# Two VectorE operations per scan level over alternating blocks, in a five-block transformer kernel on eight cores, with every engine's order written anew

## The chip, the cores and the metric

The kernel runs on all 8 cores of one Trainium2 chip, as one program without communication between the cores. The input has four sequences of 512 tokens with 128 features. Two cores share a sequence: both compute all 512 tokens up to the spiking attention, and each finishes its own 256. The metric is the device time in microseconds (us) of the slowest core; 0.2% of it, 0.42 us, is about what a measurement of this kernel can tell from no change.

## What is computed

Six residual blocks follow one another, each with a layer norm in front where the reference has one. This is the reference cut to the parts that the change is near:

```
x = x + 0.5 * ffn0(layernorm(x))      # 8 experts of 176, the two best gate scores
x = x + gla(layernorm(x))             # gated linear attention, the scan
x = x + 0.5 * ffn0(layernorm(x))
x = x + 0.5 * ffn1(layernorm(x))      # 8 experts of 512, the two best gate scores
x = x + spikes(x)                     # attention of thresholded q, k, v
x = x + 0.5 * ffn1(layernorm(x))

# gla:
v, q, lg = split(u @ W_in.T);  q = silu(q);  f = sigmoid(lg);  k = 1 - f
S = f[..., None] * S + k[..., None] * v[..., None, :]     # one token after another
o = q @ S;   o = o * sigmoid(u @ W_g1.T @ W_g2.T)
return layernorm(o, ln_w) @ W_out.T
```

All inputs and outputs are float32. Most matrix products are made of three fp32r products of high and low parts (hi*hi, lo*hi, hi*lo).

## The kernel before

The 512 tokens lie in two chunks of 256 (`HALVES`, `W = 256`), with features on the 128 partitions where a product needs it. The work is cut into parts (`norm`, `route`, `up0`, `spread0`, `down0`, `end0`, `scan`, `score`, `up1`, `down1`, `sum1`, `fire`, `look`, and the splits of weights `split0`, `split1`, `turn`), each with an instance number and steps. Four texts, `TENSOR_ORDER`, `SCALAR_ORDER`, `VECTOR_ORDER` and `GPSIMD_ORDER`, say in which order each engine runs the steps: `down0.1:2-5` is steps 2 to 5 of the down product of the second call. Nothing moves while it runs. Each engine works through its own text, and waits on semaphores where a step needs another engine's result.

- Calls 0.0 and 0.1 are the first feed-forward on chunks 0 and 1, 0.2 and 0.3 the second, 1.0 and 1.1 the large one, 1.2 the last on the core's own 256 tokens. For a pair of hidden tiles PE makes `up0` (12 products), ACT the silu `s_buf` (L1053), DVE the product `hid` (L1059) and its gated form `h_buf` (L1092), ACT the high part `h_hi` (L1098), POOL or DVE the low part `h_lo` (L1107), and PE `down0` (6 products). In the large calls DVE makes `h_hi` (L1195), DVE or POOL `h_lo` (L1205), and `sum1` turns a result (PE L1240) and adds it (DVE L1252).
- The scan of a chunk (`scan.0`, `scan.1`) is done in levels. Blocks of h = 1, 2, 4, ... 64 tokens are paired; in level h the even block gives k times its decay to its end, the odd block q times its decay from its start, and PE multiplies the two. All of it lies in rows of the tile `gw`, 256 elements wide: `gq`, `gF` (decay of q), `gR` (decay of k), `gk`, and two outputs `gX0` and `gX1` used in turn. Per level 1 to 6, DVE runs four operations of 128 elements: `k side` (L768), `q side` (L776), `decay k` (L779), `decay q` (L783). `decay q` waits for `decay k`, since it overwrites what that one reads, and the next `k side` waits on both a DVE count and the product two levels back. Level 0 has `q side 0` (L773) and one decay (L783). `decayed k` (L787), `decayed q` (L791), the state (L797, L803), the gate (L809) and the norm follow. `score` copies each level's product under a mask into `scores_sum` (L836). The norm of the next chunk or block (`norm.3`: L482, L435, L437 on DVE, the power on POOL L441, `xn` L488, transposes on PE L515, L523 on ACT, `xT_lo` L492) follows its input at once.
- `idle` steps are fillers: PE multiplies a tile of zeros, `idle_rows`, five times (three in `idle.5`). In the scans there are nine groups of five, each behind a step of the scan on DVE (the list `IDLE`). 179 filler products run in the whole kernel.
- `fire` makes the q, k, v spikes of a chunk: bias (L875), stats (L881), moments (L885), the power on POOL (L864), scaling (L891) and six comparisons (L900).
- SP issues every large load, in one fixed sequence; its order is not touched.

## Time and profile before

| | us |
|---|---|
| median of 3 runs | 210.83 (210.76 to 211.0) |
| the profiled execution's own time | 211.37 |
| its span on core 0, the slowest | 209.6 |
| spans of the other cores | 205.9 to 208.7 |
| PE busy | 194.7 (93%) |
| DVE busy | 167.5 (80%) |
| ACT busy | 108.2 (52%) |
| POOL busy | 100.5 (48%) |

The profiled execution took 0.54 us longer than the median. A busy PE counts fillers too. Four kinds of answers are used: the page of the slowest core, the chain of work that ended last, tables of busy time by stretch, and lists of instructions in order of time, whose bracket at a row's end gives the idle time before the instruction and what ended it.

### The profile page before, as it was taken

To read this page: it belongs to the slowest core of one execution; us is meant where nothing else is said; L and a number is where in the kernel's file an instruction comes from. 1 tells how busy PE (TensorE), PEld (TensorE's weight loads), DVE (VectorE), ACT (ScalarE), POOL (GpSimd) and SP (SyncE) were. 2 spreads that over 40 slices of the span, in tenths; PEclk is the share of its full clock that TensorE was granted. 3 is DMA by queue.
4 is the path that set the end of the run, shared out by engine and by line. 5 is a ranking of instruction groups with operands and counts; after the bars stand their busy time and mean duration, and the time that the engine had idled before them with its cause. 6 is when DMAs were issued, how large, how long until landed. Compare 5 with 4: busy or idle time off the path is not lost.

```text
span 209.6 us, 4437 instructions; the slowest of 8 cores (205.9 to 209.6 us)
## 1 busy us (share of the span) xinstructions
PE 194.7 (93%) x1536; PEld 181.4 (87%) x1536; DVE 167.5 (80%) x520; ACT 108.2 (52%) x267; POOL 100.5 (48%) x108
## 2 busy tenths in 40 slices
PE   7979999997899999999999999999985859999992
PEld 5879998896699898999999999999974647999991
DVE  3778878799859899988769989899887856389872
ACT  2387767751351283765578566665641000477460
POOL 7308898951511108999765553353461202044520
PEclk9999999999769999999999999999999975999998
DMA  5999231210020003030000000000000000000000
...
DMA packets 5240, 9.25 MB, mean 44 GB/s; under 512 B 698, under 2 KB 1850, under 8 KB 5218
## 3 DMA queue, kind: packets, MB, share of 16 engines
...
q8 instruction: 12, 0.20, 0.4%
...
q14 instruction: 10, 0.08, 0.1%
...
## 4 chain that ended last, share of the span: by engine, by line
PE 65%; DVE 8%; issue 2%; POOL 1%; ACT 0%; DVEq 0%; ACTq 0%
PE bank L399 60%; PE bank L1240 3%; PE bank L515 1%; POOL arstd L864 1%; DVE x L1252 1%; DVE astats L881 1%; DVE gw L875 1%; DVE scores_sum L836 1%; DVE spk L900 1%; DVE stats L482 1%; DVE gw L768 1%; DVE x_own L1252 0%; ACT y_buf L1230 0%; DVE gw L776 0%; DVE gw L779 0%
## 5 line engine op out<-in xcount | busy, mean ns | idle before, releaser
L399 PE MATMUL bank<-xT_hi,w_hi 128*128 128x256 f32 x184 | 54.7, 297 | 1.3 <-DVE hid L1059 1.1
L399 PE MATMUL bank<-xT_lo,w_hi 128*128 128x256 f32 x184 | 51.9, 282 | 0.0
L399 PE MATMUL bank<-xT_hi,w_lo 128*128 128x256 f32 x184 | 51.6, 280 | 0.0
L1183 ACT ACTIVATE hid<-bank,cols 128x256 f32<-128x256 f32 x96 | 38.9, 474 | 20.0 <-PE bank L399 19.2
L1205 POOL TENSOR_TENSOR h_lo<-hid,h_hi 128x512 fp32r<-128x512 f32 x21 | 28.0, 1335 | 39.9 <-DVE h_hi L1195 39.9
L399 PE MATMUL bank<-h_hi,w_hi 128*128 128x256 f32 x140 | 41.6, 297 | 1.7 <-POOL h_lo L1107 1.7
L399 PE MATMUL bank<-h_lo,w_hi 128*128 128x256 f32 x140 | 39.5, 282 | 0.0
L399 PE MATMUL bank<-h_hi,w_lo 128*128 128x256 f32 x140 | 39.3, 281 | 0.0
L399 PEld LDWEIGHTS bank<-xT_hi,w_hi 128*128 128x128 f32 x184 | 34.7, 189 | 3.2 <-issue 1.8
L399 PEld LDWEIGHTS bank<-xT_hi,w_lo 128*128 128x128 f32 x184 | 34.7, 189 | 0.2 <-issue 0.2
L399 PEld LDWEIGHTS bank<-xT_lo,w_hi 128*128 128x128 f32 x184 | 34.6, 188 | 0.1
L1195 DVE CAST h_hi<-hid 128x512 fp32r<-128x512 f32 x48 | 25.2, 533 | 7.3 <-PE bank L399 4.2
L399 PE MATMUL bank<-idle_rows 128*128 128x256 bf16 x179 | 27.8, 314 | 1.9 <-POOL idle_rows L1447 1.1
L399 PEld LDWEIGHTS bank<-h_hi,w_hi 128*128 128x128 f32 x140 | 26.4, 188 | 2.4 <-POOL h_lo L1107 1.6
L1107 POOL TENSOR_TENSOR h_lo<-h_buf,h_hi 128x512 fp32r<-128x512 f32 (+1 forms) x21 | 25.3, 1211 | 6.4 <-ACT h_hi L1098 6.2
L399 PEld LDWEIGHTS bank<-h_hi,w_lo 128*128 128x128 f32 x140 | 26.4, 189 | 0.0
L399 PEld LDWEIGHTS bank<-h_lo,w_hi 128*128 128x128 f32 x140 | 26.4, 188 | 0.0
L399 PEld LDWEIGHTS bank<-idle_rows 128*128 128x128 bf16 x179 | 19.2, 113 | 7.1 <-POOL idle_rows L1447 1.1
L1295 POOL TENSOR_TENSOR w_lo<-raw,w_hi 128x256 fp32r<-128x256 f32 x32 | 23.7, 760 | 2.0 <-ACT w_hi L1287 2.0
L1053 ACT ACTIVATE s_buf<-bank 128x256 f32<-128x256 f32 x44 | 16.4, 380 | 14.0 <-PE bank L399 13.9
L1205 DVE TENSOR_TENSOR h_lo<-hid,h_hi 128x512 fp32r<-128x512 f32 x27 | 20.7, 767 | 0.5
L1059 DVE TENSOR_TENSOR hid<-bank,s_buf 128x256 f32<-128x256 f32 x44 | 18.0, 417 | 2.8 <-ACT s_buf L1053 2.4
(173 smaller groups left out, 345.3 us busy)
## 6 DMA issues: line engine op xcount, KB each, us to landing
...
```

The costliest lines, as they stand in the source:

```text
L399: return nc.tensor.matmul(dst, lhsT, rhs, start=start, stop=stop)
L482: nc.vector.bn_stats(stats[:, c, t, :], src[:, t, :]).then_inc(done, 1)
L515: last = nc.tensor.transpose(side(c)[:, cut(t)], rows_[t], ident)
L768: nc.vector.tensor_tensor(xe, ke, re, ALU.mult).then_inc(v, 1)
L1053: nc.scalar.activation(s_buf[:, n % 2, :], half_of(UP[n % 2], 0), ACT.Silu).then_inc(f_silu, 1)
L1059: nc.vector.tensor_tensor(half_of(hid[:, G % 4, :], t % 2), half_of(UP[n % 2], 1), s_buf[:, n % 2, :], ALU.mult).then_inc(f_hp, 1)
L1107: engine.tensor_tensor(h_lo[:, G % RING, 0:w], h_buf[:, G % 2, 0:w], h_hi[:, G % RING, 0:w].bitcast(F32), ALU.subtract).then_inc(done, 1)
L1183: nc.scalar.activation(half_of(hid[:, G % 4, :], k), half_of(UP[G % 2], k), ACT.Silu, bias=cols[:, t:t + 1]).then_inc(m_silu, 1)
L1195: nc.vector.tensor_copy(h_hi[:, G % RING, :], hid[:, G % 4, :]).then_inc(m_hi, 1)
L1205: engine.tensor_tensor(h_lo[:, G % RING, :], hid[:, G % 4, :], h_hi[:, G % RING, :].bitcast(F32), ALU.subtract).then_inc(done, 1)
L1240: last = nc.tensor.transpose(half_of(SPREAD, 0)[:, cut(t)], y_buf[:, X % 2, cut(t)], ident)
L1295: nc.gpsimd.tensor_tensor(flat(w1_lo, low, low + w), raw1[:, k % W1_RING, part * w * P:(part + 1) * w * P], flat(w1_hi, low, low + w).bitc ...
```

## The change

In the tile `gw` the rows change places: `gk` in row 0, `gq` in row 1, `gR` in row 2, `gF` in row 3. Then one operand can run over the even blocks of one row and the odd blocks of the next. For each level 1 to 6, `sides` replaces `k side` and `q side`, and `decays` replaces `decay k` and `decay q`: two operations of 256 elements for four of 128. `decays` works in place, and takes each block's factor from the last element of the neighbouring block in `gF`. The name `decay q 0` becomes `decay 0`. The wait between the two decays is gone; `sides` waits for the `decays` of the level before and for the product two levels back, and the product of a level waits for its `sides`. The nine filler groups stay, and are named after the new steps.

All four orders are new, from the first step to the last. The rows that the prediction speaks of are shown below; the diff here is cut to the code and to one line of `VECTOR_ORDER`.

```diff
-SCAN_STEPS_V = ["q side 0", "decay q 0", *[f"{what} {n}" for n in range(1, LV)
-                                           for what in ("k side", "q side", "decay k", "decay q")],
+SCAN_STEPS_V = ["q side 0", "decay 0", *[f"{what} {n}" for n in range(1, LV) for what in ("sides", "decays")],
                 "decayed k", "decayed q", "state", "gated", "stats", "moments", "add"]
...
-IDLE = [[(0, "k side 5"), (0, "decayed q"), (0, "gated"), (0, "add"), (1, "q side 0"), (1, "k side 2"), (1, "k side 4"),
-         (1, "k side 5"), (1, "k side 6")],
+IDLE = [[(0, "sides 5"), (0, "decayed q"), (0, "gated"), (0, "add"), (1, "q side 0"), (1, "sides 2"), (1, "sides 4"),
+         (1, "sides 5"), (1, "sides 6")],
...
-    down1.1:22 sum1.1:5 down1.1:23-24 sum1.1:6 fire.0:8 sum1.1:7 norm.9:0-2 fire.1:0-8 own.0:1 look.0:0-8 norm.10:0-3
...
+    sum1.1:3 down1.1:20-21 sum1.1:4 down1.1:22-24 sum1.1:5 fire.0:6-7 sum1.1:6-7 norm.9:0-2 fire.0:8 fire.1:0-8
...
-            rows_ = [gw[:, c, n, :] for n in range(11)]
+            rows_ = [gw[:, c, n, :] for n in (1, 3, 2, 0, 4, 5, 6, 7, 8, 9, 10)]
...
+        def alternating(two_rows, h):
+
+            partitions, (row, _), _ = two_rows.ap
+            return bass.AP(two_rows.tensor, two_rows.offset, [partitions, [2 * h, W // (2 * h)], [row + h, 2], [1, h]])
+
+        def last_of_other(row, h):
+
+            partitions, _ = row.ap
+            return bass.AP(row.tensor, row.offset + 2 * h - 1, [partitions, [2 * h, W // (2 * h)], [-h, 2], [0, h]])
...
-                pe.wait_ge(v, SCAN_V[c][f"q side {lv}"])
+                pe.wait_ge(v, SCAN_V[c][f"sides {lv}" if lv else "q side 0"])
...
+            elif what == "sides":
+
                 h = LEVELS[lv]
...
+                if lv == 1:
+                    dve.wait_ge(s, SCAN_S["decay"])
+                    dve.wait_ge(v, V["decay 0"])
                 else:
+                    dve.wait_ge(v, V[f"decays {lv - 1}"])
+                    dve.wait_ge(pt, SCAN_T.index(f"level {lv - 2}") + 1)
+                nc.vector.tensor_tensor([gX0, gX1][lv % 2].rearrange("p (s two h) -> p s two h", two=2, h=h),
+                                        alternating(gw[:, c, 0:2, :], h), alternating(gw[:, c, 2:4, :], h),
+                                        ALU.mult).then_inc(v, 1)
+            elif what == "decays":
+
+                h = LEVELS[lv]
+                both = alternating(gw[:, c, 2:4, :], h)
+                nc.vector.tensor_tensor(both, both, last_of_other(gF, h), ALU.mult).then_inc(v, 1)
```

The first place is DVE in `scan.0`, from the copy of level 1's product on; `gw` rows are the scan's own operations. Before:

```order
L836 COPY_PREDICATED scores_sum<-mask,bank 128x256
L783 TENSOR_TENSOR gw<-gw 128x32x4
L768 TENSOR_TENSOR gw<-gw 128x16x8
L836 COPY_PREDICATED scores_sum<-mask,bank 128x256
L776 TENSOR_TENSOR gw<-gw 128x16x8
L779 TENSOR_TENSOR gw<-gw 128x16x8
L783 TENSOR_TENSOR gw<-gw 128x16x8
L768 TENSOR_TENSOR gw<-gw 128x8x16
L776 TENSOR_TENSOR gw<-gw 128x8x16
L779 TENSOR_TENSOR gw<-gw 128x8x16
L783 TENSOR_TENSOR gw<-gw 128x8x16
```

and now, from the same place:

```order
L840 COPY_PREDICATED scores_sum<-mask,bank 128x256 x2
L780 TENSOR_TENSOR gw<-gw 128x256
L787 TENSOR_TENSOR gw<-gw 128x16x2x8
L780 TENSOR_TENSOR gw<-gw 128x256
L787 TENSOR_TENSOR gw<-gw 128x8x2x16
L780 TENSOR_TENSOR gw<-gw 128x256
L1141 SCALAR_TENSOR_TENSOR x<-bank,x 128x256
```

Two rows (L780, L787) stand for each level that had four.

The second place is PE where `scan.0` begins. The products of `xT` with `wt` are q (and then the forget gate), with which the scan starts; those of `xT` with `w` are `up0`, those of `h` with `w` are `down0`, `gT,spread` is the gate's product. Before, ahead of q:

```order
L399 MATMUL bank<-gT,spread 128x256 x2
L399 MATMUL bank<-h_hi,w_hi 128x256
L399 MATMUL bank<-h_hi,w_lo 128x256
L399 MATMUL bank<-h_lo,w_hi 128x256
L399 MATMUL bank<-h_hi,w_hi 128x256
L399 MATMUL bank<-h_hi,w_lo 128x256
L399 MATMUL bank<-h_lo,w_hi 128x256
L399 MATMUL bank<-xT_hi,wt_hi 128x256
```

and now:

```order
L398 MATMUL bank<-xT_hi,w_hi 128x256
L398 MATMUL bank<-xT_hi,w_lo 128x256
L398 MATMUL bank<-xT_lo,w_hi 128x256
L398 MATMUL bank<-xT_hi,wt_hi 128x256
L398 MATMUL bank<-xT_hi,wt_lo 128x256
```

The gate's product and a `down0` pair stood between the last `up0` and q; now q follows `up0` at once, and one `up0` fewer has run by then.

The third place is DVE at the end of call 1.1, before the spikes of chunk 1. `spk` are the six comparisons of chunk 0, `x<-bank,gate_of,x` adds an expert's result, L482 to L492 (now L488 to L498) are the norm, and the first `gw<-bank,rstd,rows` begins the spikes of chunk 1. Before:

```order
L1252 SCALAR_TENSOR_TENSOR x<-bank,gate_of,x 128x128 x2
L900 SCALAR_TENSOR_TENSOR spk<-rows,arstd,gw 128x128 x6
L1252 SCALAR_TENSOR_TENSOR x<-bank,gate_of,x 128x128 x2
L482 BN_STATS stats<-x 128x6 x2
L435 BN_AGGR mom<-stats 128x2 x2
L437 TENSOR_SCALAR mom<-mom 128x2
L492 TENSOR_TENSOR xT_lo<-bank,xT_hi 128x256
L875 SCALAR_TENSOR_TENSOR gw<-bank,rstd,rows 128x384
```

and now:

```order
L895 TENSOR_TENSOR gw<-gw,rows 128x384 x2
L1256 SCALAR_TENSOR_TENSOR x<-bank,gate_of,x 128x128 x4
L488 BN_STATS stats<-x 128x6 x2
L441 BN_AGGR mom<-stats 128x2 x2
L443 TENSOR_SCALAR mom<-mom 128x2
L498 TENSOR_TENSOR xT_lo<-bank,xT_hi 128x256
L904 SCALAR_TENSOR_TENSOR spk<-rows,arstd,gw 128x128 x6
L879 SCALAR_TENSOR_TENSOR gw<-bank,rstd,rows 128x384
```

The six comparisons stood between the last two results of call 1.1; now they stand between the norm's low part and the first operation of the next chunk's spikes.

## Rows read from the trace of the kernel before

**Rows 1.** The cores: span and mean granted clock.

```profile
core 0: 209.6 us, clock 0.964
core 1: 208.7 us, clock 0.965
```

**Rows 2.** Core 0 by stretch: length, busy time (instructions) per engine, PEclk, DMA, GB/s.

```profile
40.00:56.00 16.00, 13.84 (x117) 12.48 (x116) 14.16 (x46) 6.78 (x19) 6.73 (x8) 0.96 0.06 18
56.00:62.00 6.00, 6.00 (x32) 6.00 (x31) 3.82 (x13) 2.92 (x9) 2.50 (x4) 0.54 0.24 89
62.00:80.00 18.00, 18.00 (x159) 16.41 (x157) 16.13 (x67) 6.58 (x18) 2.89 (x5) 1.00 0.01 2
80.00:138.00 58.00, 57.86 (x483) 56.94 (x482) 50.21 (x145) 37.36 (x94) 38.78 (x40) 1.00 0.08 19
...
154.00:173.00 19.00, 12.96 (x95) 9.86 (x94) 14.34 (x52) 2.55 (x6) 4.53 (x4) 0.94 0.01 1
```

**Rows 3.** PE on core 0 in order of time: start, us, instruction, idle before it.

```profile
49.11 0.39 PE L399 MATMUL bank<-h_hi,w_hi 128*128 128x256 f32 x1 [1.26 <-POOL h_lo L1107]
...
55.70 0.69 PE L515 MATMUL bank<-consts,xn 128*128 128x128 f32 x2 [0.59 <-DVE xn L488]
...
61.55 0.39 PE L704 MATMUL bank<-consts,gw 128*128 128x128 f32 x2
```

**Rows 4.** DVE on core 0 in order of time, scan.0.

```profile
41.12 0.69 DVE L1092 TENSOR_TENSOR h_buf<-bank,hid 128x512 f32<-128x512 f32 x1 [1.50 <-PE bank L399]
41.73 0.70 DVE L773 TENSOR_TENSOR gw<-gw 128x256 f32<-128x256 f32 x1
...
44.54 0.67 DVE L783 TENSOR_TENSOR gw<-gw 128x128 f32<-128x128 f32 x1
...
45.53 1.36 DVE L779 TENSOR_TENSOR gw<-gw 128x128 f32<-128x128 f32 x1
...
49.44 0.29 DVE L783 TENSOR_TENSOR gw<-gw 128x128 f32<-128x128 f32 x1
...
49.85 0.28 DVE L776 TENSOR_TENSOR gw<-gw 128x128 f32<-128x128 f32 x1
50.05 0.28 DVE L779 TENSOR_TENSOR gw<-gw 128x128 f32<-128x128 f32 x1
50.37 0.29 DVE L783 TENSOR_TENSOR gw<-gw 128x128 f32<-128x128 f32 x1
...
53.45 0.42 DVE L787 TENSOR_TENSOR gw<-gw 128x256 f32<-128x256 f32 x1
53.78 0.24 DVE L435 BATCH_NORM_AGGREGATE mom<-stats 128x2 f32<-128x6 f32 x2
```

**Rows 5.** One line's instructions, L768 on DVE: count, ns min/median/max, first and last start.

```profile
L768 DVE TENSOR_TENSOR gw<-gw x12: 278/284/292, 42.7 to 69.8; 128x128 f32<-128x128 f32 x12
```

**Rows 6.** POOL on core 0 in order of time, scan.0.

```profile
43.77 1.28 POOL L1107 TENSOR_TENSOR h_lo<-h_buf,h_hi 128x512 fp32r<-128x512 f32 x1 [1.64 <-ACT h_hi L1098]
45.42 1.32 POOL L1107 TENSOR_TENSOR h_lo<-h_buf,h_hi 128x512 fp32r<-128x512 f32 x1 [0.37 <-ACT h_hi L1098]
```

**Rows 7.** PE on core 7 in order of time, the same instructions as in rows 3.

```profile
55.48 0.44 PE L515 MATMUL bank<-consts,xn 128*128 128x128 f32 x2 [0.73 <-DVE xn L488]
59.47 0.41 PE L704 MATMUL bank<-consts,gw 128*128 128x128 f32 x2
```

**Rows 8.** DVE on core 0 in order of time, end of call 1.1.

```profile
157.46 1.65 DVE L900 SCALAR_TENSOR_TENSOR spk<-rows,arstd,gw 128x128 bf16<-128x128 f32 x6
...
161.04 0.43 DVE L492 TENSOR_TENSOR xT_lo<-bank,xT_hi 128x256 fp32r<-128x256 f32 x1
162.42 0.62 DVE L875 SCALAR_TENSOR_TENSOR gw<-bank,rstd,rows 128x384 f32<-128x384 f32 x1 [0.96 <-PE bank L399]
```

**Rows 9.** Core 0 in order of time, the first products.

```profile
10.66 0.64 ACT L1053 ACTIVATE s_buf<-bank 128x256 f32<-128x256 f32 x2
11.05 0.42 DVE L1059 TENSOR_TENSOR hid<-bank,s_buf 128x256 f32<-128x256 f32 x1 [0.40 <-ACT s_buf L1053]
```

More of the change, by code:

```diff
@@ L177 @@
-    scan.0:7 down0.1:3-5 scan.0:8-9 end0.1:0 scan.0:10-13 idle.0:0 norm.3:0 scan.0:14 scan.1:0-1 scan.0:15 scan.1:2-3
-    scan.0:16 scan.1:4-7 idle.0:1-2 scan.0:17 scan.1:8-10 idle.0:3-5 norm.4:0 scan.1:11 idle.0:6 scan.1:12-13
-    route.2:0 up0.2:0 scan.1:14 up0.2:1 scan.1:15 up0.2:2 route.2:1 up0.2:3 scan.1:16 up0.2:4 idle.0:7-8 spread0.2:0
-    scan.1:17 up0.2:5-6 spread0.2:1 up0.2:7-8 spread0.2:2 norm.5:0 up0.2:9-10 route.3:0 spread0.2:3 down0.2:0
-    up0.3:0-1 down0.2:1 spread0.2:4 down0.2:2 up0.3:2 spread0.2:5 up0.3:3 route.3:1 down0.2:3 up0.3:4 spread0.3:0
@@ new lines @@
+    idle.5:4-6 spread0.0:1 up0.0:5-6 idle.5:7-8 spread0.0:2 idle.5:9 up0.0:7 down0.0:0 up0.0:8 idle.5:10 spread0.0:3
+    down0.0:1 up0.0:9-10 spread0.0:4 down0.0:2 idle.5:11 up0.1:0 spread0.0:5 up0.1:1 down0.0:3 route.1:1 down0.0:4-5
+    up0.1:2-3 end0.0:0 spread0.1:0 turn.0:0 up0.1:4-5 spread0.1:1 turn.0:1 norm.2:0 up0.1:6-7 scan.0:0-1 spread0.1:2
+    scan.0:2 up0.1:8 scan.0:3 spread0.1:3 up0.1:9-10 down0.1:0 scan.0:4-5 spread0.1:4 down0.1:1-3 spread0.1:5
+    scan.0:6-7 down0.1:4-5 scan.0:8-9 end0.1:0 scan.0:10-12 idle.0:0 scan.0:13 norm.3:0 scan.0:14 scan.1:0-1
@@ new lines @@
+    scan.0:15 scan.1:2-3 scan.0:16 scan.1:4-7 idle.0:1 scan.0:17 scan.1:8 idle.0:2 scan.1:9 idle.0:3 scan.1:10
+    idle.0:4 norm.4:0 scan.1:11 idle.0:5 route.2:0 scan.1:12-13 up0.2:0 scan.1:14 up0.2:1 scan.1:15 up0.2:2 scan.1:16
+    up0.2:3 idle.0:6 scan.1:17 route.2:1 up0.2:4-5 idle.0:7-8 spread0.2:0 up0.2:6-7 spread0.2:1 norm.5:0 up0.2:8
+    spread0.2:2 up0.2:9 down0.2:0 spread0.2:3 route.3:0 up0.2:10 spread0.2:4 up0.3:0 down0.2:1 up0.3:1 spread0.2:5
+    up0.3:2 route.3:1 down0.2:2 up0.3:3 spread0.3:0 down0.2:3-4 up0.3:4 spread0.3:1 down0.2:5 up0.3:5-6 end0.2:0
@@ L784, in scan_vector @@
             elif step == "decayed k":
-                dve.wait_ge(v, V[f"decay k {LV - 1}"])
+                dve.wait_ge(v, V[f"decays {LV - 1}"])
                 dve.wait_ge(pt, SCAN_T.index(f"level {LV - 2}") + 1)
```

145 lines of the change are left out of this document (62 added, 83 removed).

## The prediction, made before the changed kernel was run

> **What bounds the kernel now.** I read the spans of the cores first: core 0 sets the time with 209.6 us, core 1 has 208.7 [rows 1]. Then the table by stretch of core 0. It shows three kinds of stage. From 62 to 80 us PE is busy for 18.00 of 18.00 us, and from 80 to 138 for 57.86 of 58 [rows 2]. There PE's own list of products, fillers among it, sets the time, and a faster DVE brings nothing. From 40 to 56 us PE is busy for only 13.84 of 16.00 us while DVE is busy for 14.16 [rows 2]. There DVE sets the time. From 154 to 173 us neither is full (12.96 and 14.34 of 19.00), which is a chain from engine to engine through the spikes. The list of PE in the first of the two open stretches shows where it stood idle: 1.26 us before 49.11, behind a low part made on POOL, and 0.59 us before 55.70, behind the norm on DVE [rows 3]. The list of DVE in the same stretch shows scan operations almost end to end, after one idle time of 1.50 us before 41.12 [rows 4]. So of all that the two-operation form takes off DVE, only what lies in `scan.0` can move the end; `scan.1` runs under a full PE. In `scan.1` the fillers stay as many as before, so they give nothing back either.
>
> **Term 1, four operations become two: -0.85 us.** A 128-element operation takes a slot of 0.20 us on DVE (49.85 to 50.05), and where `decay q` follows `decay k` at once its start comes 0.32 us later (50.05 to 50.37), 0.12 of it the wait. One whole level took 50.37 - 49.44 = 0.93 us [rows 4]. A 256-element operation of the same kind, L787, takes a slot of 53.78 - 53.45 = 0.33 us [rows 4]. The new level is two of these and one wait, that of the next `sides` for `decays`: 2 x 0.33 + 0.12 = 0.78 us, or 0.15 less. Where a copy or a norm step stands between, old and new lose the 0.12 alike and 0.14 remains. Six levels give 0.84 to 0.90, I take 0.85. The same 0.85 in `scan.1` I cost at nothing, as PE is full there. What hides it is PE's own work; if this cover were gone, up to 0.85 more would come off.
>
> The operand over alternating blocks has one dimension more than any before. The nearest row is `k side`, which ran over blocks of 1 to 32 elements with steps between them: 278 to 292 ns for all twelve, so short blocks cost nothing there [rows 5]. I take nothing for the fourth dimension. Its bounds are nothing and, as if short blocks lost all the gain, 0.85; a gain has no reason, since each element is still read once.
>
> The Trainium skill, page "VectorE: DVE Perf Modes", section "The TRN2 errata — SBUF-src ops pay a fixed extra latency per instruction", charges a VectorE operation from SBUF to SBUF 58 cycles at 0.96 GHz and one more per fp32 element. By it two 128-element operations would cost an estimated 0.39 us and one of 256 elements 0.33, so that the twelve merges of a scan would save 0.73 us. The rows say 0.40 and 0.33 without the wait, so the trace agrees.
>
> **Term 2, the scan starts sooner: -1.0 us.** Before, q and the forget gate followed a gate product and a `down0` pair on PE, and `q side 0` on DVE stood behind `h_buf` (L1092), which waited 1.50 us for PE and ran at 41.12; `q side 0` began at 41.73 [rows 4]. In the new order q follows one `up0` fewer, and ahead of the gate's product and of `down0`, and `q side 0` stands ahead of that `h_buf`. DVE can put scan work into those 1.50 us. Its bounds are 0 (the idle time only moves) and 1.50 (all of it used). I take 1.0, nearer to the row, since PE and ACT must first hand over the forget gate. PE is then late next: of its idle times 1.26 + 0.59 = 1.85 us are in rows 3, which is just what terms 1 and 2 together ask for.
>
> **Term 3, the start of the kernel: -0.3 us.** POOL now makes `centre` ahead of the first norm's power, and PE runs three more fillers ahead of the first transposes, which then come back further on. But ACT makes the first silu ahead of the gate's tanh. Before, the first `hid` (L1059) waited 0.40 us for `s_buf`, which ACT began at 10.66 [rows 9]. I take 0.3 of the 0.40. Bounds: -0.4 and, if the fillers ahead of the transposes are not made good, +0.4, the same size the other way.
>
> **Term 4, the spikes: +0.65 us.** The six comparisons of chunk 0 take 1.65 us [rows 8]. Before, they stood between the last two results of call 1.1, where DVE had nothing else. Now they stand behind `xT_lo` and ahead of L875, the first operation of chunk 1's spikes. There DVE was idle for 0.96 us [rows 8]. So 1.65 - 0.96 = 0.69 us go onto the chain; I take 0.65. Queued behind them on DVE is all of chunk 1's spikes, and on POOL and PE the power and the attention's products. Bounds 0.3 and 0.7.
>
> **Term 5, the rest of the new orders: 0, from -0.6 to +0.8.** In the stretches with a full PE another order can't gain, as its list is as long as before; it can lose where a step is called sooner than DVE has its input. POOL now splits a w1 piece before `scan.1`'s power, in the middle of DVE's scan work. The last four results of call 1.1 are now turned in two pairs, which opens one idle time of PE and closes another. I know of no row for the sum of these. The nearest are PE's two idle times in rows 3, and I take half of them both ways, a bit more for a loss.
>
> The sum is -0.85 - 1.0 - 0.3 + 0.65 + 0 = -1.5 us. Made against the profiled execution, that is 211.37 - 1.5 = 209.9, its span 209.6 becoming 208.1. That execution took 0.54 us longer than the median of 210.83, so the median should become 210.83 - 1.5 = 209.3.
>
> **Rival C, the clock (faster still).** From 56 to 62 us core 0's granted clock was 0.54 [rows 2]: mostly the lower level of 1.2 GHz, after a stretch in which PE had idle times of 1.26 and 0.59 us [rows 3]. From the transposes L515 to the transposes L704 core 0 took 61.55 - 55.70 = 5.85 us [rows 3], and core 7, at 2.4 GHz, 59.47 - 55.48 = 3.99 [rows 7]: 1.86 us for the same list. If terms 1 and 2 shorten PE's idle times ahead of 55 us, the fall may stay away. Core 1 then holds the time up, at 208.7 against 209.6, unless its own fall goes too, so I take 1.2 of the 1.86 on top: 209.3 - 1.2 = 208.1. For it speaks that core 7 kept its clock with almost the same idle times; against it, that this is so close a thing that the new kernel can fall as well. The Trainium skill, page "TensorE: Matmul & The Clock Gate", section "HAM oscillation — how this bites in real kernels", says that gaps in PE's work bring the lower clock back. The fall behind rows 3 agrees; by that rule the shorter gaps would give this rival's time.
>
> **Rival A, the shared port (slower).** In rows 4 two scan operations are long: L783 at 44.54 took 0.67 us and L779 at 45.53 took 1.36, against 0.28. POOL's L1107 ran from 43.77 to 45.05 and from 45.42 to 46.74 [rows 6]. Both scan operations ended 0.15 us behind POOL's instruction. So an operation with both inputs in SBUF waits out POOL's instruction: 0.39 and 1.08 us here. If the earlier scan start puts `q side 0`, `decay 0`, `sides 1` and `decays 1` under a row of POOL's low parts, each may wait up to 1.08 us. The place is 39 to 46 us on DVE. With term 2 gone and two such waits more than now, the sum is -0.85 - 0.3 + 0.65 + 2.16 = +1.66, or 212.5; with one more, +0.58 and 211.4. It decides from 1.5 us of added waits on, if term 2 holds. For it speaks that POOL's work is not less; against it, that only half as many scan operations are left to be caught. I take 211.8 for it. The Trainium skill, page "SBUF — State Buffer", section "SBUF: two separate sides", states this as an exclusive lock on a port pair that the two engines share, held for a whole instruction; the trace agrees. By that rule a 256-element operation also holds POOL off longer than each of two short ones, which leads to this rival.
>
> **Rival B, no gain in the scan (same).** PE's longest idle time ended with POOL's L1107, not with a scan operation [rows 3]. If the last low part of call 0.1 comes no sooner, terms 1 and 2 give the 0.3 to 0.4 us of the norm's wait alone. The sum is -0.4 - 0.3 + 0.65 = -0.05, or 210.8.
>
> **How the numbers follow.** Forecast 0.47, C 0.20, B 0.16, A 0.17. The forecast's own bounds run from 208.3 (all of term 2) to 210.4 (half of it and a loss in term 5). About 0.2% is what a measurement of this kernel can tell from no change. Faster by over 0.2% (below 210.4) are the forecast, C and a little of B: 0.70. Slower by over 0.2% (above 211.25) is most of A: 0.15. The rest, 0.15, is within 0.2%. The range from 207.6 to 211.5 takes in C with 0.5 us below it and A's mild form, and leaves out some 2 in 10.
>
> **What would show it.** Term 1: in the new list L780 and L787 have 12 rows each with slots near 0.33, and a level takes 0.78. Slots above 0.40 would show that the fourth dimension costs. Term 2: `q side 0` begins before 41 us, and the wait of `h_buf` for PE is shorter than 1.50. Terms 1 and 2 together: PE's transposes L521 of the norm stand near 53.6 instead of 55.70. Term 4: the new L879 begins at once behind L904, with no idle time. Rival C: the clock between 50 and 60 us is 1.00 on most cores. Rival A: single rows of L765 to L787 above 0.7 us, with POOL busy beside them. The prediction is wrong if PE shows new idle times between 60 and 140 us, or if the fall of the clock comes at another place and costs more.

## The result, and the profile after

The changed kernel is slower: over 20 executions the ratio to the kernel before is 1.004, with a 95% interval of 1.0024 to 1.0055, or 211.0 x 0.004 = 0.8 us. The forecast was 1.5 us faster, and its range ended at 211.5, which is 0.7 us above the 210.83 it set out from. (Some executions of either kernel are disturbed, with one die held at a lower clock; ratios leave them out, but a milder form stands in those that are kept of e4 to e11, where some cores had a granted clock of 0.81 for 4 to 15 us near 190 us, as core 1 of e6 from 190 to 205, and took up to 1.7 us longer.)

| | before | changed |
|---|---|---|
| the profiled execution's own time | 211.37 us | 212.39 us |
| its span, slowest core | 209.6 (core 0) | 210.3 (core 6) |
| spans of the other cores | 205.9 to 208.7 | 207.6 to 209.9 |
| DVE busy on the slowest core | 167.5 | 161.4 |
| PE busy on the slowest core | 194.7 | 192.7 |

DVE lost six microseconds of work, and the kernel did not get them. The cores of the changed kernel, span and mean granted clock, beside [rows 1]:

```profile
core 0: 208.1 us, clock 0.974
core 1: 209.9 us, clock 0.965
...
core 6: 210.3 us, clock 0.980
core 7: 207.6 us, clock 0.992
```

Core 7 kept the higher clock almost throughout and is no faster than core 7 before (207.8 us). The table by stretch of core 0, beside [rows 2] (length, busy time and instructions of PE, weight loads, DVE, ACT, POOL, then PEclk, DMA, GB/s):

```profile
40.00:56.00 16.00, 14.78 (x115) 12.96 (x114) 14.01 (x35) 5.64 (x15) 6.89 (x7) 0.93 0.08 18
56.00:62.00 6.00, 5.71 (x43) 5.33 (x42) 4.44 (x17) 3.85 (x12) 2.78 (x4) 0.90 0.25 89
62.00:80.00 18.00, 18.00 (x160) 16.61 (x160) 16.61 (x62) 6.90 (x18) 9.31 (x13) 1.00 0.18 49
80.00:138.00 58.00, 57.48 (x477) 56.25 (x476) 43.91 (x130) 37.24 (x93) 32.35 (x30) 1.00 0.01 5
...
154.00:173.00 19.00, 15.04 (x99) 11.93 (x100) 15.65 (x57) 1.71 (x4) 2.50 (x3) 0.82 0.01 1
```

From 40 to 56 us DVE now runs 35 instructions instead of 46 and is still busy for 14.01 us against 14.16. That is the whole riddle in one line: fewer instructions, the same time. DVE on core 0 in order of time, beside [rows 4]:

```profile
40.61 0.94 DVE L765 TENSOR_TENSOR gw<-gw 128x256 f32<-128x256 f32 x1
41.47 0.68 DVE L1096 TENSOR_TENSOR h_buf<-bank,hid 128x512 f32<-128x512 f32 x1
42.07 0.79 DVE L770 TENSOR_TENSOR gw<-gw 128x128 f32<-128x128 f32 x1
42.97 0.43 DVE L780 TENSOR_TENSOR gw<-gw 128x256 f32<-128x256 f32 x1
43.31 1.51 DVE L787 TENSOR_TENSOR gw<-gw 128x256 f32<-128x256 f32 x1
44.74 0.74 DVE L1063 TENSOR_TENSOR hid<-bank,s_buf 128x256 f32<-128x256 f32 x2
45.41 0.68 DVE L1096 TENSOR_TENSOR h_buf<-bank,hid 128x512 f32<-128x512 f32 x1
...
48.81 0.41 DVE L780 TENSOR_TENSOR gw<-gw 128x256 f32<-128x256 f32 x1
49.14 0.42 DVE L787 TENSOR_TENSOR gw<-gw 128x256 f32<-128x256 f32 x1
49.59 0.42 DVE L780 TENSOR_TENSOR gw<-gw 128x256 f32<-128x256 f32 x1
```

A level takes 49.59 - 48.81 = 0.78 us, in a slot of 0.33 and one of 0.45, as forecast. But `q side 0` (L765), `decay 0` (L770) and `decays 1` (L787) took 0.94, 0.79 and 1.51 us. POOL on core 0 at that time, beside [rows 6]:

```profile
39.98 2.72 POOL L1111 TENSOR_TENSOR h_lo<-h_buf,h_hi 128x512 fp32r<-128x512 f32 x2 [0.60 <-ACT h_hi L1102]
43.17 1.37 POOL L1111 TENSOR_TENSOR h_lo<-h_buf,h_hi 128x512 fp32r<-128x512 f32 x1 [0.47 <-ACT h_hi L1102]
```

All three lie beside these rows, and the third ended 0.28 us behind the second row. The `h_buf` of 45.41 stood behind it. PE on core 0, beside [rows 3] and [rows 7]:

```profile
46.14 0.39 PE L398 MATMUL bank<-gT,spread 128*128 128x256 f32 x1 [0.45 <-DVE h_buf L1096]
47.16 1.16 PE L398 MATMUL bank<-gw 128*128 128x128 f32 x8 [0.64 <-DVE scores_sum L840]
...
55.09 0.69 PE L521 MATMUL bank<-consts,xn 128*128 128x128 f32 x2
...
59.54 0.41 PE L710 MATMUL bank<-consts,gw 128*128 128x128 f32 x2
```

The transposes of norm.3 stand at 55.09 where the forecast wanted 53.6. Behind them core 0 kept its clock better than before: 59.54 - 55.09 = 4.45 us instead of 5.85. The end of call 1.1, beside [rows 8]:

```profile
158.43 0.61 DVE L1256 SCALAR_TENSOR_TENSOR x<-bank,gate_of,x 128x128 f32<-128x128 f32 x2 [0.60 <-PE bank L1244]
...
159.99 0.42 DVE L498 TENSOR_TENSOR xT_lo<-bank,xT_hi 128x256 fp32r<-128x256 f32 x1
160.33 1.65 DVE L904 SCALAR_TENSOR_TENSOR spk<-rows,arstd,gw 128x128 bf16<-128x128 f32 x6
161.90 0.62 DVE L879 SCALAR_TENSOR_TENSOR gw<-bank,rstd,rows 128x384 f32<-128x384 f32 x1
```

L879 follows L904 at once. From `xT_lo` to it: 1.91 us, before 162.42 - 161.04 = 1.38. The first silu of core 0, beside [rows 9], came 0.89 us sooner:

```profile
9.77 0.39 ACT L1057 ACTIVATE s_buf<-bank 128x256 f32<-128x256 f32 x1 [0.19 <-PE bank L398]
```

The stages side by side, each from a core without a fall of the clock that costs much time (core 5 before, core 7 changed). The boundaries are DVE's add of the result of call 0.0 (L1137, now L1141) and the first transposes of the norms on PE:

| stage | before | changed | difference |
|---|---|---|---|
| to the add of call 0.0 | 29.2 | 31.0 | +1.8 (mean of the cores: 29.6, 31.4) |
| to norm.3 | 25.7 | 24.2 | -1.5 |
| to norm.9 | 102.8 | 103.5 | +0.7 |
| to norm.10 | 17.5 | 18.0 | +0.5 |
| to the end | 30.7 | 30.9 | +0.2 |

Ahead of the transposes of norm.3, and again of norm.9, PE's list holds the same instructions in both kernels (389 matmul records up to norm.3 in either). The add is not such a point: the new order puts `up0.1:3`, `route.1:1` and the last fillers of the start ahead of `end0.0`, so PE has 217 matmul records behind it at the add, against 206 before. So a part of the +1.8, and of the -1.5 behind it, is only work that changed sides. Up to norm.3 the two give +0.3 us on these two cores; over all cores norm.3 came at 55.4 us in the changed kernel (core 6 aside) and at 55.2 before, 55.4 in e0.

### The profile page after: what moved, and what is told of

Same layout as the page of the kernel before. It is cut to its first block, busy times and chain, and to the rows that moved or that the text cites. A ratio compares the mean times of both kernels' runs of the same rounds, so it can differ in the third digit from the quotient of the medians.

```text
span 210.3 us, 4415 instructions; the slowest of 8 cores (207.6 to 210.3 us)
## 1 busy us (share of the span) xinstructions
PE 192.7 (92%) x1536; PEld 178.6 (85%) x1536; DVE 161.4 (77%) x496; ACT 108.8 (52%) x267; POOL 101.6 (48%) x108
## 4 chain that ended last, share of the span: by engine, by line
PE 61%; DVE 11%; issue 3%; POOL 1%; ACT 1%; DVEq 0%
PE bank L398 56%; PE bank L1244 2%; DVE spk L904 1%; DVE x L1256 1%; PE bank L521 1%; POOL arstd L868 1%; DVE hid L1063 1%; DVE stats L488 1%; DVE h_hi L1199 1%; DVE astats L885 1%; DVE gw L879 1%; DVE x_own L1256 0%; DVE scores_sum L840 0%; POOL arstd L976 0%; PE bank L692 0%
## 5 line engine op out<-in xcount | busy, mean ns | idle before, releaser
L398 PE MATMUL bank<-xT_hi,w_hi 128*128 128x256 f32 x184 | 55.3, 301 | 0.7 <-DVE w_lo L1279 0.6
L1187 ACT ACTIVATE hid<-bank,cols 128x256 f32<-128x256 f32 x96 | 39.4, 474 | 17.7 <-PE bank L398 16.5
L398 PE MATMUL bank<-h_hi,w_hi 128*128 128x256 f32 x140 | 41.0, 293 | 0.0
L398 PEld LDWEIGHTS bank<-xT_hi,w_hi 128*128 128x128 f32 x184 | 35.3, 192 | 1.9 <-DVE w_lo L1279 0.6
L398 PEld LDWEIGHTS bank<-xT_lo,w_hi 128*128 128x128 f32 x184 | 35.2, 191 | 0.1
L1111 POOL TENSOR_TENSOR h_lo<-h_buf,h_hi 128x512 fp32r<-128x512 f32 (+1 forms) x21 | 26.1, 1249 | 11.3 <-ACT h_hi L1102 11.2
L398 PE MATMUL bank<-idle_rows 128*128 128x256 bf16 x179 | 25.6, 290 | 2.9 <-POOL idle_rows L1451 1.1
L398 PEld LDWEIGHTS bank<-idle_rows 128*128 128x128 bf16 x179 | 17.1, 104 | 7.4 <-POOL idle_rows L1451 1.1
L1102 ACT ACTIVATE h_hi<-h_buf 128x512 fp32r<-128x512 f32 (+1 forms) x24 | 14.2, 593 | 11.3 <-DVE h_buf L1096 9.8
```

What stands on the lines that cost most here:

```text
L398: return nc.tensor.matmul(dst, lhsT, rhs, start=start, stop=stop)
L1102: nc.scalar.activation(h_hi[:, G % RING, 0:w], h_buf[:, G % 2, 0:w], ACT.Copy).then_inc(f_hi, 1)
L1111: engine.tensor_tensor(h_lo[:, G % RING, 0:w], h_buf[:, G % 2, 0:w], h_hi[:, G % RING, 0:w].bitcast(F32), ALU.subtract).then_inc(done, 1)
L1187: nc.scalar.activation(half_of(hid[:, G % 4, :], k), half_of(UP[G % 2], k), ACT.Silu, bias=cols[:, t:t + 1]).then_inc(m_silu, 1)
```

## The experiments

Each ran 8 to 12 times beside the kernel before (the changed kernel 20 times). The last column is the median span of all cores whose mean granted clock was 0.99 or more: it shows the work without most of the clock's falls. The kernel before itself gave 206.3, 206.5, 206.6, 206.6 and 206.9 us there beside the five groups of runs (4 to 19 cores each), so differences of 0.4 us in this column are not shown by it. The ratios set each run against the kernel before on the same chip; a ratio of one group against that of another is less sure than its interval.

| run | ratio | 95% interval | at 0.99 or more |
|---|---|---|---|
| e0 before again | 1.0011 | 0.9986 to 1.0035 | 206.5 us |
| changed | 1.0040 | 1.0024 to 1.0055 | 207.8 |
| e15 changed again | 1.0031 | 0.9999 to 1.0063 | 207.7 |
| e1 merge alone | 0.9965 | 0.9941 to 0.9989 | 205.1 (8 cores) |
| e2 orders alone | 1.0155 | 1.0123 to 1.0187 | 209.2 (8 cores) |
| e3 start of before | 0.9983 | 0.9964 to 1.0002 | 206.8 |
| e4 comparisons back | 1.0073 | 1.0037 to 1.0109 | 208.2 (2 cores) |
| e5 piece later | 1.0002 | 0.9979 to 1.0024 | 207.4 |
| e6 decays later | 0.9968 | 0.9945 to 0.9990 | 206.9 |
| e7 rest as before | 1.0003 | 0.9968 to 1.0037 | 205.9 (2 cores) |
| e8 decays behind h_buf | 0.9986 | 0.9953 to 1.0020 | 207.0 |
| e9 old, new, old | 0.9968 | 0.9940 to 0.9996 | 206.4 |
| e10 old, new, new | 0.9979 | 0.9954 to 1.0004 | 207.0 |
| e11 add sooner | 1.0005 | 0.9978 to 1.0033 | 207.1 |
| e12 three moves | 0.9957 | 0.9923 to 0.9991 | 206.2 |
| e13 power first | 1.0008 | 0.9976 to 1.0039 | 207.4 |
| e14 four moves | 0.9934 | 0.9897 to 0.9971 | 205.6 |
| e16 fillers sooner | 1.0006 | 0.9982 to 1.0030 | 207.6 |
| e17 five moves | 0.9918 | 0.9889 to 0.9947 | 205.8 |

**Work or clock.** e0 is the kernel before, unchanged.

> The kernel before, once more, for the spans of all eight cores in many executions. Only one execution of it was profiled, and its cores took 205.9 to 209.6 us at a mean granted clock of 0.964 to 0.981. In the changed kernel cores at a clock of 0.992 and above still took 207.2 us or more. Theory 'work': the changed list itself is longer, so at an equal granted clock a core of the kernel before takes about 1.5 us less than one of the changed kernel. Theory 'clock': at an equal granted clock the cores take the same, and the changed kernel's slowest core only meets a worse fall. The median should stay at 211.0.

Theory "work" holds: at such a clock a core of the kernel before takes 206.5 us (5 of 80 core spans), of the changed one 207.8 (34 of 120). The mean granted clock over all cores went the other way, 0.975 before and 0.984 changed. So the lists are 1.3 us longer. That only 0.8 us of it shows in the time, the fewer falls may explain.

**The change in its two halves.** e1 keeps the four old orders, with each `sides` and `decays` in the place of the first of its pair:

```diff
-    up0.1:7-8 down0.1:3 scan.0:0-4 up0.1:9 score.0:0 down0.1:4
-    scan.0:5-8 up0.1:10 down0.1:5 score.0:1 scan.0:9-10
+    up0.1:7-8 down0.1:3 scan.0:0-3 up0.1:9 score.0:0 down0.1:4
+    scan.0:4 up0.1:10 down0.1:5 score.0:1 scan.0:5
```

> All four orders of the kernel before; only the scan's four operations per level become two. Theory 'merge gains': the undisturbed core shows the merge saving 0.15 us a level, scan.0 ends some 0.85 us sooner, and the time is 211.0 - 0.85 = 210.2, ratio 0.996. Theory 'no gain': the norm of chunk 1 behind POOL's low parts ends the scan stage, so PE's transposes of norm.3 stand where they stood and the time is 211.0 within 0.2. Theory 'port': single scan operations wait for POOL longer than before, 211.5 or more.

Measured 0.9965, or -0.74 us: the merge gains. Norm.3's transposes came at 54.3 us on average over the cores (e0 55.4), and the three longest scan operations of a core took 0.70, 0.53 and 0.62 us instead of 0.70, 0.65 and 1.37: beside the merge, waits for POOL shrank. Where such an operation takes 0.41 us (0.29 before the merge), these are waits of 0.62 us in all, against 1.74 in the kernel before. So e1 does not show what the merge is worth by itself: 1.12 us of DVE's waits went away with it. From norm.3 to norm.9 nothing was won: 103.1 us on core 5, 102.8 before.

e2 has the new orders and the four operations.

> The new orders with the four operations per level of the kernel before, each pair in the place of its merged operation. Changed kernel: 212.3. Theory 'sum': the merge is worth its 0.85 here as well, so this takes 213.2. Theory 'merge hidden': something else sets the end of the scan in the new order, and it takes 212.3 within 0.3. In both, the orders alone are what costs the time.

It takes 1.15% or 2.4 us more than the changed kernel, and 1.5 more on the cores at 0.99. The sum theory is right and too small: 0.5 us of it lie ahead of norm.3 (55.9 against 55.4, core 6 aside), with waits for POOL of 2.00 us on core 0, near the 2.13 of the changed kernel. Another 0.9 lie from there to norm.9 (104.4 against 103.5), 0.7 of them between norm.3 and norm.4 (12.3 against 11.6 on cores without a fall there), where `scan.1` runs. In the new orders `scan.1` is not under a cover that hides it all.

**The start.** e3 takes each order up to `end0.0` from the kernel before.

> The changed kernel with every engine's order taken from the kernel before up to the end of call 0.0 (end0.0), and the new one behind it. In the changed kernel the result of call 0.0 was added at 31.0 us, before at 29.8 (core 7). Theory 'start': the start costs 1.2 us of the changed kernel's time, so this takes 212.3 - 1.2 = 211.1, ratio to before 1.000. Theory 'elsewhere': PE's full stretch from 62 to 140 us evens it out, and the time stays at 212.3.

It won 0.57% or 1.2 us, the sum of theory "start", but it does not show that the start alone costs this. On cores 1, 3 and 5 call 0.1 ended 1 us later behind the add of call 0.0 than on the five others (21.1 to 21.2 us against 20.1). All cores run one program. Core 4 and core 1, `decays 1` being L790 here:

```profile
43.97 0.42 DVE L790 TENSOR_TENSOR gw<-gw 128x256 f32<-128x256 f32 x1
43.98 1.56 POOL L1114 TENSOR_TENSOR h_lo<-h_buf,h_hi 128x512 fp32r<-128x512 f32 x1 [0.61 <-ACT h_hi L1105]
```

```profile
44.03 1.29 POOL L1114 TENSOR_TENSOR h_lo<-h_buf,h_hi 128x512 fp32r<-128x512 f32 x1 [0.59 <-ACT h_hi L1105]
44.06 1.55 DVE L790 TENSOR_TENSOR gw<-gw 128x256 f32<-128x256 f32 x1
```

On core 4 DVE was 10 ns ahead and POOL paid 0.27 us; on core 1 POOL was 30 ns ahead and DVE paid 1.13 us. The transposes of norm.3 on core 4, then core 1:

```profile
54.75 0.44 PE L524 MATMUL bank<-consts,xn 128*128 128x128 f32 x2 [0.65 <-DVE xn L497]
```

```profile
55.86 0.44 PE L524 MATMUL bank<-consts,xn 128*128 128x128 f32 x2 [0.64 <-DVE xn L497]
```

On the five cores that escaped the long wait they came at 54.1 us on average, on the three others at 55.9, no sooner than the changed kernel's 55.4, where all eight cores have it. So e3's gain is the start and an escape from the wait for POOL in one. Against e1 it tells more: both have the merge and the old start, e1 the old order behind `end0.0` and e3 the new one. Norm.3 came at 54.3 us in e1 and at 54.8 in e3, where a gain of 1.0 us would have needed 53.3, so the new order of this stage won nothing.

e5 and e11 look for the start's loss in single steps. ACT of the changed kernel on core 7:

```profile
19.41 0.38 ACT L1057 ACTIVATE s_buf<-bank 128x256 f32<-128x256 f32 x1 [0.67 <-PE bank L398]
...
20.98 0.63 ACT L1291 ACTIVATE w_hi<-raw 128x512 fp32r<-128x512 f32 x1 [1.09 <-DMA raw<-in_w]
21.51 0.62 ACT L1102 ACTIVATE h_hi<-h_buf 128x512 fp32r<-128x512 f32 x1
22.04 0.36 ACT L1057 ACTIVATE s_buf<-bank 128x256 f32<-128x256 f32 x1
```

```diff
-    up0.0:3-4 down0.0:0-1 up0.0:5-6 split0.0:5 up0.0:7 route.1:0 split1.0:0 down0.0:2 up0.0:8 turn.0:0 down0.0:3
+    up0.0:3-4 down0.0:0-1 up0.0:5-6 split0.0:5 up0.0:7 route.1:0 down0.0:2 up0.0:8 turn.0:0 down0.0:3 split1.0:0
```

> The changed kernel with one step of SCALAR_ORDER moved: the first large weight piece (split1.0:0, L1291) stands behind down0.0:3 instead of ahead of down0.0:2 and up0.0:8. In the changed kernel it stood in ACT's queue at 19.9 us and waited 1.09 us for its transfer; the silu of up0.0:8 behind it began at 22.04, before at 21.61, although the one ahead was 0.9 us sooner. Theory 'transfer in ACT's queue': this wait is the start's loss, and the result of call 0.0 is added at 30.2 instead of 31.0 and the time falls by 0.8 to 211.2. Rival 'several small ones': PE has to wait a little further on for POOL's low part of the same call, as POOL's weight pieces now come later, and less than 0.3 us is won.

The add came at 30.8 us on average over the cores without an early fall of the clock, against 31.2 in the changed kernel and 31.0 in the runs beside it that have the same start. That is 0.2 to 0.4 us: the rival is nearer. The ratio fell by 0.38%, the 0.8 us of the theory, though the two intervals meet at 1.0024. By the stage, the wait is real, but only a part of the loss. e11 moves the result of call 0.0:

```diff
-    up0.1:2-3 end0.0:0 spread0.1:0 turn.0:0
+    up0.1:2 end0.0:0 up0.1:3 spread0.1:0 turn.0:0
...
-    route.1:9 up0.1:2 end0.0:0 norm.2:0-1 up0.1:3
+    route.1:9 end0.0:0 up0.1:2 norm.2:0-1 up0.1:3
```

> The changed kernel with the result of call 0.0 (end0.0) one up0 sooner on PE and ahead of the hid of up0.1:2 on DVE, which is nearly its place in the kernel before. Theory 'start lost': the add of call 0.0 was 1.2 us later than before because the start lost that time; moved, it comes at 30.3 instead of 31.0 and the whole kernel gains 0.7. Rival 'place': the later add is mostly its later place in a list that PE works through without a pause; the add comes sooner but the transposes of norm.3 stay at 55.3, and the time stays at 212.0.

The cores at 0.99 took 207.1 instead of 207.8, as theory "start lost" has it, but norm.3 came at 55.0 us on average, little ahead of the 55.1 to 55.4 of the changed kernel's two profiles, and the intervals of the ratios overlap. So the rival is not out; PE's count at the add (211 records instead of 217) is on its side. Here core 0 alone escaped the long `decays 1`, and its norm.3 came at 54.2 us; on core 1, with an add 1.4 us sooner, it came at 54.3.

**The wait for POOL.** e6:

```diff
-    scan.0:1-3 up0.1:9-10 down0.1:4 scan.0:4-5
+    scan.0:1-2 up0.1:9-10 scan.0:3 down0.1:4 scan.0:4-5
```

> The changed kernel with decays 1 (scan.0:3, L787) of scan.0 moved behind the two hid operations of up0.1:9-10. In the changed kernel it began at 43.45 on core 7, behind POOL's low part of 43.31, and took 1.51 us instead of 0.41, on all eight cores. Theory 'port': it waited out POOL's instruction; the two hid operations read a PSUM bank and need not wait, so they go ahead at 43.5, decays 1 begins near 44.3 and waits 0.3 to 0.5 us; call 0.1 ends 0.6 us sooner and the time falls from 212.0 to 211.4. Rival 'long operation': the duration belongs to the shape of decays 1 (blocks of two elements) and not to POOL; then it takes 1.5 us at its new place as well, and nothing is won.

Core 7:

```profile
44.21 1.35 POOL L1111 TENSOR_TENSOR h_lo<-h_buf,h_hi 128x512 fp32r<-128x512 f32 x1 [0.48 <-ACT h_hi L1102]
44.51 0.76 DVE L1063 TENSOR_TENSOR hid<-bank,s_buf 128x256 f32<-128x256 f32 x2
45.19 0.66 DVE L787 TENSOR_TENSOR gw<-gw 128x256 f32<-128x256 f32 x1
```

`decays 1` took 0.66 us and the two `hid`, which read a PSUM bank and one SBUF tile, their usual time beside POOL's instruction. Call 0.1 ended 19.2 us behind the add of call 0.0 instead of 19.8 to 19.9, on every core: theory "port", to the tenth. The ratio fell by 0.7%, twice what this stage shows; the nearest ends of the two intervals are 0.34% apart, which is what it shows. e8 goes one step further:

```diff
-    scan.0:1-3 up0.1:9-10 down0.1:4 scan.0:4-5
+    scan.0:1-2 up0.1:9-10 down0.1:4 scan.0:3-5
```

> The changed kernel with decays 1 of scan.0 (scan.0:3) moved further back than in the run before this: behind the two hid operations and behind the h_buf of down0.1:4. With it behind the hid operations alone it took 0.67 us instead of 1.51, and call 0.1 ended 0.7 us sooner (19.2 us behind the add of call 0.0 instead of 19.9). Theory 'end of call 0.1': the stage ends with the chain h_buf, h_hi, POOL's low part, PE, and not with the scan, so a sooner h_buf ends it sooner still: 18.9 us, time 0.9 us below the changed kernel's 212.0. Rival 'scan': the scan itself ends the stage, later decays cost it, and it falls back to 19.5 us or more.

No wait is left at `decays 1`, and call 0.1 ended 19.1 us behind the add. Norm.3 came at 54.6 us. The scan steps could be put off without a loss, which speaks for the first theory, but the further gain was 0.1 and not 0.3.

**The comparisons.** e4 puts `fire.0:8` back between the last two results:

```diff
-    sum1.1:5 fire.0:6-7 sum1.1:6-7 norm.9:0-2 fire.0:8 fire.1:0-8
+    sum1.1:5 fire.0:6-7 sum1.1:6 fire.0:8 sum1.1:7 norm.9:0-2 fire.1:0-8
```

> The changed kernel with one step of VECTOR_ORDER moved back: the six comparisons of chunk 0 (fire.0:8) stand between the last two results of call 1.1 again, as before the change. The forecast costed the new place at +0.65 us. Theory 'term 4': chunk 1's spikes start up to 0.65 us sooner, and the time falls from 212.0 to 211.4. On cores without a fall of the clock the stretch from the transposes of norm.9 to those of norm.10 took 18.0 us in the changed kernel against 17.6 with the old order, so by the traces I now expect 0.4 of it: 211.6. Rival 'list': PE's fillers set this stretch, and it stays at 212.0.

Both are wrong: 1.0073 against 1.0040, and though the two intervals overlap, the stages are 0.4 us longer in sum. DVE on core 7:

```profile
156.75 0.60 DVE L1256 SCALAR_TENSOR_TENSOR x<-bank,gate_of,x 128x128 f32<-128x128 f32 x2
157.27 1.66 DVE L904 SCALAR_TENSOR_TENSOR spk<-rows,arstd,gw 128x128 bf16<-128x128 f32 x6
158.85 0.60 DVE L1256 SCALAR_TENSOR_TENSOR x<-bank,gate_of,x 128x128 f32<-128x128 f32 x2
...
162.31 0.62 DVE L879 SCALAR_TENSOR_TENSOR gw<-bank,rstd,rows 128x384 f32<-128x384 f32 x1 [1.49 <-PE bank L398]
```

From norm.9 to norm.10 it took 17.5 us instead of 18.0, but from norm.7 to norm.9 49.0 instead of 48.0: the new order turns the last two results back to back, so DVE's idle time between them is 0.60 us, too short for 1.65 us of comparisons.

**Behind 62 us.** e7 takes every order from `norm.4` on from the kernel before.

> The changed kernel up to the norm of norm.4 (about 66 us), and behind it the orders of the kernel before on every engine, with the merged scan operations. Between the transposes of norm.3 and norm.9 both kernels have the same PE work, and a core without a fall of the clock took 102.8 us before and 103.5 changed. Theory 'late loss': the new order costs 0.7 us there and 0.4 in the spikes, so this takes 212.0 - 1.1 = 210.9. Rival 'carried over': the 0.7 us comes from scan.1, ahead of the cut, and only the 0.4 comes back: 211.6. Against both: the old order of the last third met falls of the clock near 170 us on most cores, about 1 us each, so that the slowest core may lose again what the others win.

Core 5, without a fall near 55 us, took 102.8 us from norm.3 to norm.9 (cores 0, 1 and 3 102.7) and 17.5 to norm.10: theory "late loss", 0.7 to 0.8 and 0.5. The total gained only 0.4%, and the two intervals overlap. More cores met falls of the clock: 21 of its 56 core spans have a mean clock below 0.965, against 18 of 160 in e5 and e6 on the same chip and 2 of 120 in the changed kernel. One piece of the late loss, core 7 of the changed kernel:

```profile
95.76 0.74 POOL L1299 TENSOR_TENSOR w_lo<-raw,w_hi 128x256 fp32r<-128x256 f32 x1
95.87 0.66 DVE L443 TENSOR_SCALAR mom<-mom 128x2 f32<-128x2 f32 x1
...
97.50 0.39 PE L398 MATMUL bank<-gT,spread 128*128 128x256 f32 x1 [0.41 <-DVE h_buf L1096]
```

e13 swaps two steps of POOL:

```diff
-    down0.3:0-1 split1.0:28 norm.6:0 down0.3:2-4
+    down0.3:0-1 norm.6:0 split1.0:28 down0.3:2-4
```

> The changed kernel with one step of GPSIMD_ORDER moved: the power of norm.6 ahead of a weight piece (split1.0:28) instead of behind it. In the changed kernel that piece ran from 95.78 to 96.53 us beside norm.6's last VectorE step L443, which took 0.67 us instead of 0.17, and PE stood idle for 0.60 us behind it, at 96.81. Theory 'port again': L443 takes 0.17, the idle time shrinks by 0.4 us, and the stretch from the transposes of norm.3 to those of norm.9 takes 103.1 instead of 103.5. Rival 'other cause': the stretch stays at 103.5, and the 0.7 us against the old order lie in many small places.

Core 1:

```profile
95.63 0.17 DVE L443 TENSOR_SCALAR mom<-mom 128x2 f32<-128x2 f32 x1
...
95.88 0.70 POOL L447 TENSOR_TENSOR rstd<-mom,small 128x2 f32<-128x2 f32 x1 [0.32 <-DVE mom L443]
```

From norm.3 to norm.9: 103.1 us instead of 103.5, as theory "port again" has it.

**Together.** e9 and e10 join long pieces of old and new.

> Three parts: all orders of the kernel before up to end0.0, the new ones up to norm.4 with decays 1 behind the hid operations, and those of the kernel before behind that, with merged scan operations. By the stages on cores without a fall of the clock: transposes of norm.3 at 54.4 us (before 55.3), from there to norm.9 102.8 (changed 103.5), to norm.10 17.5 (changed 18.0), to the end 30.8. That is a span of 205.5 against 207.3 before and 207.7 changed. If the slowest core decides as before, the time is 1.5 to 2 us below before: ratio 0.992. Rival 'clock': the old order of the last third meets two falls of about 1 us, so that the slowest core keeps most of its time, and the ratio is 0.996 like the merge alone.

> The same first two parts, and behind norm.4 the orders of the changed kernel. By the stages: 54.4 + 103.5 + 18.0 + 30.9 = 206.8 on a core without a fall, which is above the run with the old last part by 1.3, but here only one fall near 160 us is met instead of two. Theory 'stages': this takes 1 us more than that run. Rival 'clock': it takes the same or less, ratio 0.994.

Neither beats the merge alone. e9's stages came near (core 6: 103.4 to norm.9 with a fall near 54 us, 17.5, 30.7), but its slowest core paid the clock, as the rival said; e10 is within the error of e9. The single moves did better: e12 is e5, e8 and e11 in one.

> The changed kernel with three single moves together: the weight piece later on ACT, the result of call 0.0 sooner, decays 1 behind h_buf. Alone they brought a core at a granted clock of 0.99 and above from 207.8 us to 207.4, 207.2 and 207.0. Theory 'they add up': 0.4 + 0.6 + 0.8 = 1.8, a core at such a clock takes 206.0, and the ratio to before is 1.004 - 0.008 = 0.996 or less. Rival 'one loss seen three times': all three only bring the last h_buf of call 0.1 sooner, and together they give no more than the best alone, 207.0, ratio 0.999.

> All four moves. If the power's move alone shortens its stretch by 0.4 us, this takes 0.4 less than the three moves: ratio 0.994.

> The changed kernel itself, for a ratio on the same chip as the three runs beside it. It was 1.0040 [1.0024, 1.0055] over 20 executions; I expect 1.004 within 0.003, and cores at a clock of 0.99 and above at 207.8 us.

They add up for the most part: 207.7 became 206.2 with three (1.5 us of the 1.8 asked for) and 205.6 with four, and the ratio 1.0031 became 0.9957 and 0.9934 on one chip. So these are separate losses. With `decays 1` out of POOL's way in both, e12 against e8 also shows what the two moves in the start are worth: 206.2 against 207.0 us, and norm.3 at 53.9 against 54.6 (cores with an early fall aside).

**The early fall of the clock.** The slowest core of the changed profile, core 6, and core 7 in the same stretch (columns as above):

```profile
10.00:15.00 5.00, 5.00 (x33) 4.80 (x32) 3.27 (x10) 3.41 (x7) 1.16 (x1) 0.66 1.01 320
```

```profile
10.00:15.00 5.00, 4.82 (x40) 4.12 (x38) 3.80 (x14) 4.84 (x9) 1.00 (x2) 1.00 0.98 312
```

Core 6 ran at 1.2 GHz for 3.4 us from 10.6 on, behind PE idle times of 0.84, 0.61 and 0.56 us, and made its add at 32.7 us. e16 names nine fillers sooner; net, six products move, as three stood behind the transposes of norm.1 already:

```diff
-    idle.5:0-2 norm.0:0 route.0:0 up0.0:0-1 norm.1:0 idle.5:3 up0.0:2-3
+    idle.5:0-2 norm.0:0 idle.5:3-4 route.0:0 up0.0:0-1 norm.1:0 idle.5:5 up0.0:2-3
...
-    idle.5:4-6 spread0.0:1
+    idle.5:6 spread0.0:1
```

> The changed kernel with nine of PE's fillers moved to sooner places in the start: six behind the transposes of norm.0, where PE stood idle for 0.60 us on every core, and three behind those of norm.1. Their number stays. Eight of the twelve profiled executions with the new start show one or two of their eight cores at 1.2 GHz for 3.4 us from 9.4 to 11.2 us on; none of the six with the old start does. Such a core was the slowest one in most of them. Theory 'idle PE brings the early fall': without the idle time no core falls there, the slowest core is 0.5 us faster on average, and the nine fillers no longer stand ahead of up0.0:5, so a core without a fall gains too: 207.7 becomes 207.2, ratio 1.001. Rival 'ACT's queue': up0.0:5 waits for the silu behind ACT's two weight pieces anyway, and the early fall comes from the waits for weight transfers; the spans stay at 207.7 and a core still falls.

> The four moves of e14 and the fillers sooner. e14 was 0.9934 of before, 205.6 us on cores at a clock of 0.99 and above. By the first theory this takes another 0.5 us off: ratio 0.991; by the rival it stays at 0.9935.

No core fell near 10 us in e16 or e17, but four of the twelve other profiles of the new start show none either, so two profiles settle nothing; this stays open. The work did not get shorter (207.6 us), as the rival said; the ratio, 1.0006, is what the theory asked for, but its interval reaches 1.0030. e17 is the fastest kernel of the study: 0.9918 of before, 1.7 us less, and against e14 (0.9934) within the error.

## Why the prediction was wrong

- **Term 1, the merge, -0.85: the operations right, the worth partly luck.** Slots of 0.33, levels of 0.78, no price for the fourth dimension, as forecast. e1 measured -0.74 [0.9941 to 0.9989], but 1.12 us of waits for POOL went away with it. Where those waits stayed (e2 against the changed kernel), the merge brought norm.3 only 0.5 us sooner. Its second half, "`scan.1` hidden at nothing", held with the old orders and not with the new: there another 0.9 us lay behind norm.3.
- **Term 2, the scan starts sooner, -1.0: the step that failed.** I took it that DVE work put into an idle time is won, and put at nothing its waits for POOL and what now stands behind it. `q side 0` came at 40.95 us on average (core 6 aside; 41.4 in e0), before 41 as asked, and on core 0 DVE's idle time of 1.50 us was gone: between 34 and 56 us it never waited longer than 0.88 us. But the term won nothing: with the old start and the merge, norm.3 came at 54.8 us with the new order from `end0.0` on (e3) and at 54.3 with the old one (e1). What ends this stage is not the scan but the last two big `h_buf`, POOL's low parts and the result of call 0.1 (e6, e8). The scan steps that came sooner stood ahead of those `h_buf`, and waited for POOL: 0.53 + 0.50 + 1.10 = 2.13 us in the changed kernel, 0.29 + 0.38 + 1.07 = 1.74 before, and 0.62 with the merge in the old order (e1). `decays 1` alone waited 1.1 us on all eight cores; behind the `hid` and `h_buf` it gives back 0.7 to 0.8 us.
- **Term 3, the start, -0.3: wrong sign, the second step that failed.** The first silu was 0.89 us sooner, and yet the start loses. I priced the first product and stopped there. How much it loses is known only in part: e3's 1.2 us holds an escape from POOL too; the two moves in the start are worth some 0.8 us once `decays 1` is out of the way (e12 against e8). The wait of 1.09 us for a transfer in ACT's queue gives 0.2 to 0.4 of it by the stage (e5), the place of the result up to 0.6 by the spans (e11).
- **Term 4, the comparisons, +0.65: the stretch right, the edit wrong.** The stretch lost 1.91 - 1.38 = 0.53 us, within my bounds. But undone in the new order it costs more (e4), since it also makes the last result wait.
- **Term 5, the rest, 0: +0.7 us** from norm.3 to norm.9 and 0.2 at the end, together just beyond its bound of +0.8. 0.4 of it is one wait of a norm step for POOL (e13). PE's idle time behind that wait, at 97 us, is the sign that the forecast named: new idle time between 60 and 140 us.
- **Rival C, the clock:** a gain, but from another place. The mean granted clock rose from 0.975 to 0.984, which may have hidden about 0.5 us of the loss. Falls near 55 us, where the rival expected it, are as many as before: on 8 of the 16 cores of the changed kernel's two profiles (the first and e15), on 9 of 16 before (the first and e0). Those near 170 us went from 15 of 16 cores to 4 of 16; why is open.
- **Rival A, the port:** its time, 211.8, is near what came, by luck: its mechanism is at work, but not by its sum. It asked for 2.16 us of waits more than before; 0.39 were added. Only against the merge in the old order are there 1.51 us more. **Rival B** named what ends the stage, POOL's last low part, and priced it mildly.

The sum of the stages: +0.3 up to norm.3, where -1.85 was forecast by terms 1 and 2 and -0.3 by term 3, then 0.7 + 0.5 + 0.2. That is +1.7 us on two single cores; all cores at 0.99 show +1.3, and the time 0.8. The merge is in the +0.3 with a gain of 0.5 to 1.1 us at norm.3 (e2 and e1), so the new orders cost 0.8 to 1.4 us up to there.
